# One Mamba-2 block over an image: B, C and dt projected by channels, a new order of the queues, and the statistics of x first

**Profile.** The page is one execution under the profiler, slowest core; times in us unless marked ns, Lnnn a source line. Parts: engine busy times, 40 slices in busy tenths (PEclk is TensorE's granted clock), DMA queues, the critical chain, the costliest instruction groups (busy, mean ns, idle before and its releaser), DMA issues.

```text
span 4274.7 us, 116348 instructions
## 1 busy us (share of the span) xinstructions
PE 3972.1 (93%) x44558; PEld 3394.3 (79%) x44558; DVE 3975.5 (93%) x7357; ACT 3319.1 (78%) x5252; POOL 3529.8 (83%) x2566
## 2 busy tenths in 40 slices
PE   0279999999999999999999999999999999999996
PEld 0268888888888888888888888888888888888886
DVE  8789999999999999999999999999999999999992
ACT  0068888888888888888888888888888888888884
POOL 0158898898889889888888988988898898889885
PEclk9989999999999999999999999999999999999998
DMA  9301111111111111111111111111111111111111
GB/s 393 136 20 39 39 39 40 38 39 46 39 38 39 39 39 39 45 40 37 41 39 39 39 44 35 41 42 38 39 39 41 36 41 44 39 39 39 40 29 34
DMA packets 115201, 213.40 MB, mean 50 GB/s; under 512 B 20064, under 2 KB 86496, under 8 KB 111584
## 3 DMA queue, kind: packets, MB, share of 16 engines
q1 hardware_dynamic: 114656, 205.97, 15.4%
HBM read 155.57 MB, written 50.33 MB: 48 GB/s over the span
## 4 chain that ended last, share of the span: by engine, by line
PE 67%; DVE 15%; issue 9%; POOL 4%; ACT 3%; DMA 1%; DVEq 0%; POOLq 0%; SPq 0%; ACTq 0%
PE shared L1118 18%; PE conv L1118 13%; PE shared L1157 10%; PE shared L1198 4%; PE shared L1208 4%; PE shared L1287 4%; PE ybank L1252 3%; PE ybank L1232 3%; PE shared L1265 3%; PE shared L1135 3%; DVE acc L839 2%; DVE yboth L787 2%; POOL S L448 2%; POOL R L405 2%; PE shared L1218 2%
## 5 line engine op out<-in xcount | busy, mean ns | idle before, releaser
L405 POOL TENSOR_TENSOR R<-dAs,cst 128x1024 fp32r<-128x1024 f32 x384 | 731.4, 1905 | 347.8 <-DVE sm L941 280.7
L839 DVE SCALAR_TENSOR_TENSOR acc<-conv,wcv,acc 128x504 f32<-128x504 f32 x1152 | 817.2, 727 | 51.3 <-ACT acc L608 27.2
L843 DVE SCALAR_TENSOR_TENSOR acc<-conv,wcv,acc 128x504 f32<-128x504 f32 x1152 | 817.0, 732 | 6.8
L474 POOL TENSOR_TENSOR yboth<-ya,yboth 128x512 f32<-128x512 f32 x384 | 496.1, 1292 | 79.8 <-ACT ya L547 79.4
L428 POOL TENSOR_TENSOR L<-L,G 128x512 f32<-128x512 f32 x384 | 493.7, 1292 | 3.2 <-ACT L L662 3.1
L967 DVE TENSOR_TENSOR yboth<-ybank,Xboth 64x512 f32<-64x512 f32 (+1 forms) x576 | 396.1, 688 | 103.3 <-PE ybank L1252 91.4
L481 POOL TENSOR_TENSOR ylo<-yboth,yhi 128x768 fp32r<-128x768 f32 x256 | 470.9, 1850 | 8.0 <-ACT yhi L556 8.0
L608 ACT ACTIVATE acc<-conv,bcv,wcv 128x512 f32<-128x512 f32 x384 | 297.2, 774 | 155.9 <-DVE acc L869 155.9
L1118 PE MATMUL conv<-xhi,win_lo 128*128 128x512 f32 x1152 | 369.7, 429 | 32.6 <-DVE acc_bc L843 13.4
L547 ACT ACTIVATE ya<-shared,bet,gam 128x512 f32<-128x512 f32 x384 | 299.2, 779 | 118.9 <-POOL yboth L474 78.3
L439 POOL TENSOR_TENSOR Xboth<-Xboth,dt 128x1024 f32<-128x1024 f32 x192 | 366.2, 1907 | 10.8 <-ACT Xboth L628 5.3
(11 more groups left out here) (131 smaller groups left out, 10634.6 us busy)
## 6 DMA issues: line engine op xcount, KB each, us to landing
xt<-in_x_channels_dram SPq DMA_DIRECT2D x64, 768.0 KB, 4.2
xres<-in_x_dram SPq DMA_DIRECT2D x512, 96.0 KB, 2.4
out_dram<-xres SPq DMA_DIRECT2D x512, 96.0 KB, 2.2
yboth<-in_x_channels_dram SPq DMA_DIRECT2D x8, 2048.0 KB, 9.8
acc<-in_x_channels_dram SPq DMA_DIRECT2D x8, 2048.0 KB, 9.7
Xboth<-in_x_channels_dram SPq DMA_DIRECT2D x8, 2048.0 KB, 9.7
yboth<-in_L_conv_W_in_dram SPq DMA_DIRECT2D x2, 790.0 KB, 9.1
Xboth<-in_W_out_dram SPq DMA_DIRECT2D x1, 1152.0 KB, 8.4
```

The costliest lines, as they stand in the source:

```text
L405: pool.tensor_tensor(R[:, :, :, :].rearrange("p s h l -> p (s h) l"), a, tri.unsqueeze(1).to_broadcast([128, 16, W]), ALU.mult).then_inc(s ...
L474: pool.tensor_tensor(yz[:, m], ya[:, :], yz[:, m], ALU.mult).then_inc(sem["yp"], 1)
L839: return dve.scalar_tensor_tensor(out=a[:, :, 1:W], in0=s3[:, :, 0:W - 1], scalar=weight(ky, 0), in1=a[:, :, 1:W], op0=ALU.mult, op1=ALU.add)
L843: return dve.scalar_tensor_tensor(out=a[:, :, 0:W - 1], in0=s3[:, :, 1:W], scalar=weight(ky, 2), in1=a[:, :, 0:W - 1], op0=ALU.mult, op1=A ...
```

**Timings so far.**

| | before |
|---|---|
| median of 3 runs | 4280.56 us (4278.55 to 4281.75) |
| profiled execution, own time / span | 4276.6 us / 4274.7 us |
| mean granted TensorE clock | 0.991 |
| TensorE busy | 3972.1 us (93%) |
| VectorE busy | 3975.5 us (93%) |
| GpSimd busy | 3529.8 us (83%) |
| ScalarE busy | 3319.1 us (78%) |
| chain that ended last, by engine | PE 67%, DVE 15%, issue 9%, POOL 4%, ACT 3% |

**Computes.**

```python
x0 = group_norm(x, groups=32)                 # statistics over the whole image
zxbcdt = x0 @ W_in                            # 384 -> 768 (z) + 768 (x) + 16 (B) + 16 (C) + 12 (dt)
z, xBC = zxbcdt[..., :768], zxbcdt[..., 768:1568]
dt = softplus(zxbcdt[..., 1568:] + dt_bias)
xBC = silu(conv3x3_depthwise(xBC) + b_conv)   # SAME padding, 800 channels
x_inner, B, C = xBC[..., :768], xBC[..., 768:784], xBC[..., 784:]
y = ssd(x_inner * dt, A * dt, B, C, chunk=64) + x_inner * D   # 12 heads of 64, one chunk = one image row
y = layernorm(y) * gamma + beta
out = x + (y * silu(z)) @ W_out
```

**Modification.**

- B, C and dt become a seventh tile of the projection by channels (76 columns of the split W_in: B at 0, C at 32, dt at 64), which goes into the convolution's banks like the others; ScalarE copies the 12 rows of dt out, and TensorE transposes them to tokens. The fp32 product by tokens and the transposes of B and C are gone.
- The order of all five queues within a step, and that of the shared banks (`FILLS`), are new. `decay_matrix(·, 1)`, `decay_sums` and `b_and_c` move from a step's end to the next one's start, and the six tiles of z stand together.
- The blocks of x for the statistics are loaded and worked on from the start; the weights are loaded among them and split by ScalarE and GpSimd, W_out after them. The last block comes in four parts.
- The first row of x is scaled by VectorE. Taps that would read outside the image (the first row's and the last row's) are left out, and so is the presetting of the sums.

```diff
-    ("yT", 0, 2, "ya", 1), ("yT", 1, 2, "ya", 2), ("yT", 2, 2, "ya", 3), ("cet", 0, 1, "cet", 1),
+    ("df", 1, 1, "L", 2), ("yT", 0, 2, "ya", 1), ("se", 0, 1, "de", 1), ("bcg", 0, 1, "gb", 3),
...
+                if n == 2:
+                    for k in range(2):
+                        sp.dma_start(wst[k], W_in[128 * k:128 * k + 128, 0:2 * DI]).then_inc(s_wst[k], 16)
+                    sp.dma_start(wtail, W_in[:, 2 * DI:].rearrange("(k p) n -> p k n", p=128)).then_inc(s_wtail, 16)
...
 # sync, per step
+                store(q, 2)
+                load_residual(r, 0)
+                store(q, 3)
+                store(r, 0)
+                load_residual(r, 1)
+                store(r, 1)
+                load_x(j)
+                load_residual(r, 3)
+                load_residual(r, 2)
...
-            def take_bc(t):
+            def take_dt(t):
+                wait(act, "cv_mm", t, 1)
+                wait(act, "bcg_mm", t.back(1), 0)
+                act.activation(dtv, conv_bank(t, BC)[DT0:DT0 + NH, :], ACT.Copy).then_inc(sem["dtv"], 1)
...
 # vector, ahead of the rows
-            for m in range(MT):
-                ins = dve.tensor_scalar(acc[:, 0, m], acc[:, 1, m], bcv[:, m:m + 1], None, ALU.add)
+            for k in range(KC):
+                for b in range(B):
+                    v = xt[:, k, W * b:W * b + W]
+                    last = dve.tensor_scalar(v, v, gn_s[:, k, b:b + 1], gn_t[:, k, b:b + 1], ALU.mult, ALU.add)
+            last.then_inc(sem["xn"], 2)
...
 # tap
+                if t.first() and k < 6:
+                    if k == 1:
+                        dve.tensor_scalar(this, src, weight(1, 1), bias, ALU.mult, ALU.add).then_inc(sem["tap"], 2)
+                    elif k == 3:
+                        left(a3, 1).then_inc(sem["tap"], 2)
+                    elif k == 5:
+                        right(a3, 1).then_inc(sem["tap"], 2)
+                    return
+                if t.last() and k >= 6:
+                    return
...
 # conv_input
+                if o in (1, 2):
+                    wait(pe, "dtv", t, o - 1)
+                if tile == BC:
+                    last = project(conv_bank(t, tile)[0:BCW, :], 2 * DI, t.parity, BCW)
+                else:
+                    last = project(conv_bank(t, tile)[:, :], DI + 128 * tile, t.parity)
...
-            def bc_dt_tokens(t):
-                for p in range(PR):
-                    for k in range(KC):
-                        last = pe.matmul(bank[:, NBC * p:NBC * p + NBC], xt[:, k, 128 * p:128 * p + 128], wbc[:, k], ...)
+            def dt_tokens(t):
+                wait(pe, "dtv", t, 1)
+                settle(pe)
+                for p in range(PR):
+                    last = pe.transpose(bank[:, NH * p:NH * p + NH], dtv[:, 128 * p:128 * p + 128], cst[0:NH, IDENT:IDENT + NH])
...
 # tensor, per step (the order after)
+                decay_matrix(r, 1)
+                conv_input(t, 1)
+                y_transposed(q, 0)
+                decay_sums(r)
+                b_and_c(r)
+                y_transposed(q, 1); y_transposed(q, 2); scan_state(q, 2)
+                conv_input(t, 2)
+                y_transposed(q, 3); c_channels(r, 0); y_transposed(q, 4)
+                x_tokens(r, 0); c_channels(r, 1); x_tokens(r, 1)
+                conv_input(t, 3)
+                y_transposed(q, 5); decay_matrix(r, 2); y_from_state(r, 0); y_in_row(r, 0, 0); y_in_row(r, 0, 1)
+                x_tokens(r, 2); conv_input(t, 4); x_tokens(r, 3)
+                out_pair(q, 0); out_pair(q, 1); decay_matrix(r, 3)
+                conv_input(t, 5); z_tile(r, 0..5)
+                scan_state(r, 0); y_from_state(r, 1); x_tokens(r, 4); decay_matrix(r, 4)
+                y_in_row(r, 1, 0); y_in_row(r, 1, 1); c_channels(r, 2); x_tokens(r, 5)
+                conv_input(n, BC)
+                scan_state(r, 1); decay_matrix(r, 5); y_from_state(r, 2); dt_tokens(n)
+                y_in_row(r, 2, 0); y_in_row(r, 2, 1)
+                conv_input(n, 0); out_pair(q, 2); decay_matrix(t, 0); out_pair(q, 3)
```

More of the change, by code:

```diff
@@ L39 @@
 BC = MT
-B0, C0 = 0, 32
+B0, C0, DT0 = 0, 32, 64
 BCP = C0 + NS
-WIN = 2 * DI
-NBC = 2 * NS + NH
+BCW = DT0 + NH
+WIN = 2 * DI + BCW
 GN_EPS, LN_EPS = 1e-5, 1e-5
@@ L216, in build @@
         s_wst = [semaphore(f"s_wst{k}") for k in range(KC)]
+        s_whi = semaphore("s_whi")
+        s_wtail = semaphore("s_wtail")
+        s_part = [semaphore(f"s_part{i}") for i in range(TAIL)]
         s_wsplit = semaphore("s_wsplit")
@@ L270, in build @@
         spare = [yboth[:, BROWS * TOK:], accs[:, BROWS * TOK:]]
-        wst = [spare[k % 2][:, 0:W_in.shape[1]] for k in range(KC)]
-        wost = Xboth[:, 0:MT * C].rearrange("p (m n) -> p m n", n=C)
-        bnst = spare[0][:, 0:KC * B * NBLK * 6].rearrange("p (k b n s) -> p k b n s", k=KC, b=B, n=NBLK)
+        wst = [v[:, 0:2 * DI] for v in (xt[:, :, :].rearrange("p k n -> p (k n)"), spare[1], xt[:, :, :].rearrange("p k n -> p (k n)"))]
+        wtail = ya[:, 0:KC * (W_in.shape[1] - 2 * DI)].rearrange("p (k n) -> p k n", k=KC)
+        wost = yboth[:, 0:MT * C].rearrange("p (m n) -> p m n", n=C)
+        tails = [(0, NS, 2 * DI + B0), (NS, 2 * NS, 2 * DI + C0), (2 * NS, 2 * NS + NH, 2 * DI + DT0)]
+        NBLOCK = KC * NBLK
+        bnst = spare[0][:, 0:KC * B * (NBLK + TAIL - 1) * 6].rearrange("p (k b n s) -> p k b n s", k=KC, b=B, n=NBLK + TAIL - 1)
         gmat = spare[1][:, 0:KC * KC * 128].rearrange("p (k j c) -> p k j c", k=KC, j=KC)
@@ L303, in load_block @@
                     sp.wait_ge(s_stat, B * (n - 2))
-                sp.dma_start(stage[n % 3], xch[128 * k:128 * k + 128, BROWS * blk:BROWS * blk + BROWS].rearrange("p h n -> p (h n)")
-                             ).then_inc(s_chunk[n % 3], 16)
-            for n in range(KC * NBLK):
-                if n == 2:
[L309 to L312, removed]
+                parts = TAIL if n == NBLOCK - 1 else 1
+                rows = BROWS // parts
+                for i in range(parts):
+                    at = BROWS * blk + rows * i
+                    sp.dma_start(stage[n % 3][:, rows * i * TOK:rows * (i + 1) * TOK],
+                                 xch[128 * k:128 * k + 128, at:at + rows].rearrange("p h n -> p (h n)")).then_inc(
+                                     s_chunk[n % 3] if parts == 1 else s_part[i], 16)
+            for n in range(NBLOCK):
+                if n == 2:
+                    for k in range(2):
+                        sp.dma_start(wst[k], W_in[128 * k:128 * k + 128, 0:2 * DI]).then_inc(s_wst[k], 16)
+                    sp.dma_start(wtail, W_in[:, 2 * DI:].rearrange("(k p) n -> p k n", p=128)).then_inc(s_wtail, 16)
+                if n == 6:
+                    sp.wait_ge(s_wsplit, 1)
+                    sp.dma_start(wst[2], W_in[256:384, 0:2 * DI]).then_inc(s_wst[2], 16)
+                if n == 5:
                     sp.dma_start(wcv[:, :, :], W_conv[0:DI, :].rearrange("(m p) k -> p m k", p=128)).then_inc(s_small, 16)
@@ L370, in _ @@
             pool.memset(mhalf24, -0.5).then_inc(s_pow, 1)
+            for k in range(KC):
+                pool.wait_ge(s_whi, k + 1)
+                pool.tensor_tensor(win_lo[:, k, 0:2 * DI], wst[k], win_hi[:, k, 0:2 * DI].bitcast(F32), ALU.subtract).then_inc(s_wsplit, 1)
+            for n, (a, b, at) in enumerate(tails):
+                pool.wait_ge(s_whi, KC + n + 1)
+                pool.tensor_tensor(win_lo[:, :, at:at + b - a], wtail[:, :, a:b], win_hi[:, :, at:at + b - a].bitcast(F32),
+                                   ALU.subtract).then_inc(s_wsplit, 1)
             pool.wait_ge(s_pow, 1)
@@ L389, in shift_row @@
             def shift_row(n):
-                if not n.exists():
+                if not n.exists() or n.first():
                     return
@@ L484, in _ @@
             for j, k, n, t, r, q, o in steps():
-                decay_state(q, 1)
+                scale_BC(q, 2, "ce")
+                scale_BC(q, 1, "be")
+                decay_steps(q, 5)
+                masked(q, 2, 0)
                 x_dt(q, 2)
+                masked(q, 2, 1)
                 decay_steps(r, 0)
-                masked(q, 2, 0)
-                masked(q, 2, 1)
+                scale_row(n)
+                for m in range(0, 4):
+                    ln_scale(q, m)
+                decay_steps(r, 1)
                 scale_BC(q, 2, "be")
                 decay_state(q, 2)
[L492 to L496, removed]
                 decay_steps(r, 2)
-                scale_BC(r, 0, "ce")
                 gated(q, 0)
@@ L501, in _ @@
                 gated(q, 1)
+                scale_BC(r, 0, "ce")
+                gated(q, 2)
+                scale_BC(r, 1, "ce")
+                gated(q, 3)
                 masked(r, 0, 1)
-                scale_BC(r, 1, "ce")
-                gated(q, 2)
+                gated(q, 4)
                 x_dt(r, 0)
-                gated(q, 3)
+                gated(q, 5)
                 scale_BC(r, 0, "be")
```

(215 more changed lines are left out.)

164 lines of the change are left out of this document (58 added, 106 removed), and 16 rows, old and new, of the table FILLS.

**Effect.** The kernel needs nearly the same time, 0.23% more.

The kernel after takes 4290.96 us (median of 17 runs, 4288.09 to 4292.24), the one before 4280.49 us beside it (17 runs, 4278.55 to 4284.29): a ratio of 1.0023, 95% interval 1.0016 to 1.0031. It is slower by 10.5 us, where 80 us less were forecast.

What follows compares the result with a forecast made beforehand. The prediction took the middle rows as bounded by TensorE, with VectorE close behind. From 4280 us it took 35 us in the middle, 35 us at the ends and 10 us for better order, giving 4200 us, range 4130 to 4270 us.

Steps and rivals of the forecast that it cites:

- 35 us less TensorE work in the middle: Middle rows: TensorE's net saving of 0.55 us per row gives 35 us over 64 rows.
- 35 us at the two ends: Start and ends: 16 us from earlier statistics, about 7 us before the first projection, perhaps 12 us from skipped taps.
- 10 us by better order: A further 10 us off the total, put to the better order.
- what the change takes from TensorE's own work should mostly reach the end: Middle rows: TensorE idles only about 0.9 us of a 62.46 us row, so its saved work should mostly shorten the time.
- the 0.55 us forecast: TensorE per row: fp32 product (2.61 us) and transposes (0.44) go; projection (2.07) and narrow transposes (at most 0.44) come.
- The way to the other side that I named: Chain between VectorE's taps and two projection banks lengthens; rows wait 2 us more, ending at 4338 us; slower overall: 0.11.
- the 16 us for the earlier statistics: Start: statistics begin near 8 us instead of 24.99 us, with W_in's loads in between; 16 us taken off.
- the 7 us between the statistics and the first projection: Start: VectorE scaling x and no presetting of sums take about 7 us off the 30 us before the first projection.

**Why the prediction was wrong.**

The forecast was 4200 us, from 35 us less TensorE work in the middle, 35 us at the two ends and 10 us by better order. The kernel took 4290.96 us against 4280.49 us.

*The step that failed: "what the change takes from TensorE's own work should mostly reach the end".* It rested on TensorE being busy 98.5% of the middle. The work did shrink, by 0.42 us per row of the 0.55 us forecast (the forecast's own terms give 0.54), but TensorE's idle time grew by 0.79 us per row, and the row went from 62.48 to 62.85 us: 22 us more over 60 rows, where 45 us less (35 by work, 10 by order) were forecast over all 64. The main cause is that in the new kernel the row is set by a closed loop of waits through TensorE, ScalarE and GpSimd, one turn of which took 62.86 us in the trace. The joint projection of B, C and dt stands beside a stretch of that loop in which ScalarE and GpSimd work, and not on it, while the new order made ScalarE late in that stretch. That the projection is not on the loop is shown by leaving six of its nine matmuls out: TensorE's busy time fell by 1.27 us per row and the row by 0.03 us (62.82 us). A high share of busy time showed that TensorE was nearly full; it didn't show that any given microsecond of its work was on the path.

*The new order.* I allowed it a gain of 10 us; it opened new waits. In it ScalarE stands idle 5.05 us of each row for VectorE's taps of the last tile, with four gates (the SiLU of z), a copy of the state and the next exponentials behind it. With that one wait moved behind the gates, and the copy of the state ahead of them, the kernel took 4265.85 us with a row of 62.46 us: 0.39 us less per row, about as much as the row had grown, and a kernel 0.26% faster than before (ratio 0.9974, 0.9963 to 0.9985). So the growth of the row goes with that one wait. But that row is no shorter than the 62.48 us of before, though TensorE's busy time is 0.6 us per row less (60.94 against 61.55 us): TensorE still waits 48.5 us of the 2000 us in the middle for GpSimd. The way to the other side that I named (taps and the two projection banks) had the right kind, waits made by the order, but the wrong place: TensorE's three waits in the middle are all for GpSimd (54.9 us in 2000 us, against 25.1 us before, for VectorE and ScalarE), and the one for GpSimd's masked product came in part from the late ScalarE: it fell from 14.6 to 6.8 us when the gates were moved. Two attempts at the other stretch of the loop, GpSimd's run of 13 us between a row's first transposed y and the next row's first in-row product on TensorE, made the row longer (66.52 and 63.38 us), so how much of the row it holds was not shown, and why the saved work does not reach the end even with ScalarE's order mended stays open beyond these waits.

*The order against the projection.* With the old fp32 product put back into the new order the kernel took 4438.73 us, so nothing shows the projection itself at fault. In that run 2.61 us of TensorE work stood on the loop and the row was 2.47 us longer, where the six matmuls beside the loop were worth 0.03 us. The traces show the one on the chain of waits and the other not; the product was not run at a second place. What the new order alone costs against the old one remains open.

*The ends.* 35 us were forecast, and the two ends together gave 6 to 7 us. Marked at the subtraction that opens each row's projections (`x_low`), the start and the first rows gave 22.6 us and the draining took 16.3 us back; marked at z, the start gave 16.7 us and the last two rows took 10.1 us back, since `x_low` had moved to an earlier place in its row. The prediction had no loss at the end at all. What causes it was not shown by a run; every run with the new order had it, with and without the joint projection (185.6 to 193.0 us from the last `x_low` on, against 169.3 us before).

*The start.* Two of its terms were too large. Of the 16 us for the earlier statistics, 5.3 us came: they began at 8.46 us as forecast, but VectorE then waited 9.9 us for blocks of x, the first of them (4.12 us) for a block whose load was issued behind W_in's, and ended at 139.96 us. The forecast had W_in's loads come in between and gave them hardly a price (17 us earlier, 16 us taken off). Of the 7 us between the statistics and the first projection 4.2 us came (29.9 to 25.6 us), because VectorE's copy of the group scales took 5.00 us beside GpSimd's subtraction for W_out; with the subtraction later it took 0.18 us, as it had in the kernel before. The Trainium skill, page "SBUF — State Buffer", section "Who interferes with whom", says that a VectorE copy can enter a mode that takes a pair of ports shared with GpSimd, that whoever issues first gets the pair for the whole instruction, and that a VectorE instruction with two SBUF inputs contends with a GpSimd instruction that reads SBUF. The traces agree: the subtraction started first, at 151.38 us, and ended at 156.41 us, the copy at 156.45 us; and when the subtraction was moved beside `x_low`, which has two such inputs, it was that which took 5.12 us instead of 1.76 us.

**What to carry to other kernels.**

Where five queues run in a fixed order with lags between rows, price a change by the closed loop of a row: write down the chain of waits over one full period, and count only what lies on it. An engine at 98% is not proof that its work is on the loop: six matmuls per row beside it were worth 0.03 us here, and with a product of 2.61 us on it the row was 2.47 us longer. In a new order look first for the engine that idles in front of work that is ready (here 5 us of ScalarE, worth 0.39 us of the row). Price the draining as well as the start, and cut both at more than one mark: when a stage has moved within the row, what the start seems to win by it the draining seems to lose (here 22.6 and 16.3 us by one mark, 16.7 and 10.1 us by another).

**What the runs showed of the hardware that was not expected.**

VectorE's small copy (24 columns, 0.18 us alone) took 5.00 us while a GpSimd subtraction of 2304 columns ran, and a subtraction of 1536 columns on VectorE 5.12 us instead of 1.76 us beside the same one: the one ended 0.04 us and the other 1.62 us after GpSimd's end, as if they had stood still until then. The third block of x, issued at 3.56 us behind W_in's, was there only at 22.3 us.
